# Loading x a second time with pixels first, and moving each tile's outer row differences to GpSimd

**Trace summary.** The page is one execution under the profiler, slowest core; times in us unless marked ns, Lnnn a source line. Parts: engine busy times, 40 slices in busy tenths (PEclk is TensorE's granted clock), DMA queues, the critical chain, the costliest instruction groups (busy, mean ns, idle before and its releaser), DMA issues.

```text
span 1717.8 us, 27558 instructions
## 1 busy us (share of the span) xinstructions
PE 1686.3 (98%) x9852; PEld 1430.2 (83%) x9852; DVE 1514.1 (88%) x2233; ACT 1256.9 (73%) x2022; POOL 78.8 (5%) x93
## 2 busy tenths in 40 slices
PE   7997999999999999999999999999999999999998
PEld 6776888888888888888888888888888888888765
DVE  6867899999999988998989989999898989988997
ACT  2666777878888788887888878887888667664442
POOL 1000000100000000000000000000000000000000
PEclk9999999999999999999999999999999999999999
DMA  7744477756767657766667758666567555654786
GB/s 301 246 134 140 135 222 231 215 177 229 211 207 219 203 191 235 215 207 191 208 212 224 215 163 251 211 208 210 172 219 214 166 151 180 176 158 146 206 237 167
DMA packets 68724, 343.62 MB, mean 200 GB/s; under 512 B 7664, under 2 KB 12016, under 8 KB 44272
## 3 DMA queue, kind: packets, MB, share of 16 engines
q1 hardware_dynamic: 58944, 275.60, 45.5%
q0 software_dynamic: 9072, 66.06, 19.3%
q10 hardware_dynamic: 576, 0.20, 0.0%
HBM read 207.62 MB, written 133.17 MB: 198 GB/s over the span
## 4 chain that ended last, share of the span: by engine, by line
PE 93%; DVE 5%; issue 1%; DMA 1%; ACT 1%; DVEq 0%; POOL 0%; ACTq 0%; POOLq 0%
PE conv_ps L625 15%; PE conv_ps L627 14%; PE conv_ps L626 14%; PE gram_ps L738 12%; PE gram_ps L766 7%; PE wide_ps L715 6%; PE wide_ps L708 6%; PE wide_ps L625 3%; PE wide_ps L627 3%; PE wide_ps L626 3%; PE conv_ps L680 2%; PE wide_ps L698 2%; PE gram_ps L771 1%; PE conv_ps L642 1%; PE conv_ps L854 1%
## 5 line engine op out<-in xcount | busy, mean ns | idle before, releaser
L625 PE MATMUL conv_ps<-win_hi,wc_hi 128*128 128x512 f32 x1104 | 464.9, 421 | 0.0
L627 PE MATMUL conv_ps<-win_hi,wc_lo 128*128 128x512 f32 x1104 | 441.2, 400 | 0.0
L626 PE MATMUL conv_ps<-win_lo,wc_hi 128*128 128x512 f32 x1104 | 440.7, 399 | 0.0
L910 ACT ACTIVATE xt<-wide_ps 128x512 f32<-128x512 f32 x256 | 152.0, 594 | 209.0 <-PE wide_ps L708 208.0
L738 PEld LDWEIGHTS gram_ps<-xt,et 128*128 128x128 f32 x2048 | 248.3, 192 | 13.2 <-issue 2.9
L738 PE MATMUL gram_ps<-xt,et 128*128 128x129 f32 x2048 | 251.2, 275 | 2.4 <-ACT et L913 2.0
L627 PEld LDWEIGHTS conv_ps<-win_hi,wc_lo 128*128 128x128 f32 x1104 | 208.6, 189 | 53.3
L625 PEld LDWEIGHTS conv_ps<-win_hi,wc_hi 128*128 128x128 f32 x1104 | 208.5, 189 | 42.4 <-issue 1.9
L626 PEld LDWEIGHTS conv_ps<-win_lo,wc_hi 128*128 128x128 f32 x1104 | 208.6, 189 | 42.2 <-issue 1.9
L945 ACT ACTIVATE win_hi<-points 128x1024 fp32r<-128x1024 f32 x184 | 195.7, 1064 | 44.5 <-DVE points L1285 35.0
L1290 DVE TENSOR_TENSOR win_lo<-points,win_hi 128x1024 fp32r<-128x1024 f32 x184 | 223.9, 1217 | 4.1 <-ACT win_hi L945 4.0
(11 more groups left out here) (195 smaller groups left out, 2578.7 us busy)
## 6 DMA issues: line engine op xcount, KB each, us to landing
x_ring<-in_x SPq DMA_DIRECT2D x128, 512.0 KB, 5.0
out<-far_sum SPq DMA_DIRECT2D x63, 1024.0 KB, 4.1
out<-stage POOLq DMA_DIRECT2D x63, 1024.0 KB, 11.8
x_pair<-in_x SPq DMA_DIRECT2D x114, 512.0 KB, 5.5
x_tile<-in_x SPq DMA_DIRECT2D x48, 1152.0 KB, 5.6
x_tile<-in_x SPq DMA_DIRECT2D x16, 1088.0 KB, 5.0
x_tile<-in_x SPq DMA_DIRECT2D x4, 512.0 KB, 12.1
points<-in_x SPq DMA_DIRECT2D x3, 512.0 KB, 9.5
```

The costliest lines, as they stand in the source:

```text
L625: pe.matmul(ps_out, w_hi, m_hi, start=start, stop=False)
L626: pe.matmul(ps_out, w_hi, m_lo, start=False, stop=False)
L627: return pe.matmul(ps_out, w_lo, m_hi, start=False, stop=stop)
L910: act.activation(xt[:, s % 2, SUB * h:SUB * (h + 1), 1:GRAM], xt_ps.rearrange("n (s c) -> n s c", c=CH), ACT.Identity).then_inc(xt_ready, 1)
```

**Old kernel.**

- median of 3 runs: 1720.03 us (1719.11 to 1720.61)
- the profiled execution's own time: 1719.56 us
- its span, from the first to the last instruction: 1717.8 us
- mean granted TensorE clock: 0.993 of full
- busy: TensorE, VectorE, ScalarE, GpSimd: 98%, 88%, 73%, 5%
- moved by DMA: 343.62 MB, 200 GB/s over the span

**Reference program.**

```python
x = x + conv1x1_attention(_gn(x))        # layer 0
x = x + conv3x3(_gn(x), L1_conv_weight)  # layer 1
# conv1x1_attention: qkv = w_qkv x; k = softmax(k over pixels);
#   context = k v^T per head; out = w_out (context^T q) + b_out
# _gn: group norm, 32 groups, eps 1e-5; x: (8, 128, 128, 128) fp32
```

**Patch.** A second input, `x_turned`, holds x with pixels first, a column of ones ahead of the channels, one contiguous 128 x 8 x 129 array per block; it is laid out ahead of the launch. SyncE loads it straight into `xt`, which has three buffers in place of two (`TURNED`). The transposes of x, their evictions and semaphores are gone; the transposes of the exponential use the two PSUM banks in turn. A ring buffer is loaded again after the key product four blocks before. `load_turned(s + 3)` comes behind `split_low(s)` in the order of events, and waits for the gram product and the low part of block s. The head takes ten blocks in place of eight, the last one and a half of whose sums stand behind the variance's product, and half a block between the mean's and the variance's. `outer` moves to GpSimd's queue with a further wait, for `near_taken` of the tile before. Five 128 x 128 temporaries of the chain move into `native_win`, and the memset of the ones is dropped, so nine constants are waited for and not ten.

```diff
+TURNED = 3
-HEAD_BLOCKS = 8
+HEAD_BLOCKS = 10
@@ first_step_events
-    out = [("load_tile", 0), ("load_tile", 1)]
+    out = [("load_turned", 2), ("load_tile", 0), ("load_tile", 1), ("load_turned", 0), ("load_turned", 1)]
...
+        out += [("load_turned", b - 1 + TURNED)] if b else []
         out += [("turn", b, 1), ("evict", b, 1)]
@@ step_events
-        out += [("split_high", s), ("add_gram", s), ("split_low", s)]
+        out += [("split_high", s), ("add_gram", s), ("split_low", s), ("load_turned", s + TURNED)]
@@ build
+        chain_sb, a_full, a_rows, second = (native_win[:, 1, 0, n, 1:1 + CH] for n in range(QUADS))
+        form = native_win[:, 1, 1, 0, 1:1 + CH]
-        xt = sb("xt", [128, 2, 2 * SUB, GRAM])
+        xt = sb("xt", [128, TURNED, 2 * SUB, GRAM])
-        xt_ps, et_ps = wide_ps[:, 2, :], wide_ps[:, 3, :]
+        et_banks = (wide_ps[:, 2, :], wide_ps[:, 3, :])
@@ sync
+            def load_turned(s):
+                if s < 2:
+                    sp.wait_ge(cov_done, 1)
+                elif s >= TURNED:
+                    sp.wait_ge(gram_done, s - TURNED + 1)
+                    if not in_head(*divmod(s - TURNED, BLOCKS)):
+                        sp.wait_ge(part_low_ready, splits(s - TURNED))
+                q, b = divmod(s, BLOCKS)
+                sp.dma_start(xt[:, s % TURNED, :, :], x_turned[q, b]).then_inc(turned_loaded[s % TURNED], 16)
...
-                            sp.wait_ge(xt_done, 2 * (at[0] - RING) + 2)
+                            sp.wait_ge(key_done, at[0] - RING + 1)
@@ tensor
             def turn(s, h):
                 n = 2 * s + h
-                if n:
-                    pe.wait_ge(xt_ready, n)
+                pe.wait_ge(exp_ready, s + 1)
+                if n >= 2:
+                    pe.wait_ge(et_ready, n - 1)
                 for i in range(SUB):
-                    last = pe.transpose(xt_ps[:, i * 128:(i + 1) * 128],
-                                        x_ring[:, s % RING, h * HALF + i * 128:h * HALF + (i + 1) * 128], ident[:, :])
-                last.then_inc(xt_done, 1)
-                pe.wait_ge(exp_ready, s + 1)
-                if n:
-                    pe.wait_ge(et_ready, n)
-                for i in range(SUB):
-                    last = pe.transpose(et_ps[:, i * 128:(i + 1) * 128],
+                    last = pe.transpose(et_banks[h][:, i * 128:(i + 1) * 128],
@@ gram_product
+                pe.wait_ge(turned_loaded[s % TURNED], 16 * (s // TURNED + 1))
                 for h in range(2):
-                    pe.wait_ge(xt_ready, 2 * s + h + 1)
                     pe.wait_ge(et_ready, 2 * s + h + 1)
@@ head
-                if n:
-                    head_moments(n - 1)
-            head_moments(HEAD_BLOCKS - 1)
+                if 1 <= n < HEAD_BLOCKS - 1:
+                    head_moments(n - 1, 0)
+                    head_moments(n - 1, 1)
...
             column(MEAN, gmat[:, :], moments[:, 0:1]).then_inc(mean_done, 1)
+            head_moments(HEAD_BLOCKS - 2, 0)
             pe.wait_ge(var_in_ready, 1)
             column(VAR, gmat[:, :], var_in[:, :]).then_inc(var_done, 1)
+            head_moments(HEAD_BLOCKS - 2, 1)
+            for h in range(2):
+                head_moments(HEAD_BLOCKS - 1, h)
@@ scalar, evict
-                act.wait_ge(xt_done, n + 1)
-                act.activation(xt[:, s % 2, SUB * h:SUB * (h + 1), 1:GRAM], xt_ps.rearrange("n (s c) -> n s c", c=CH),
-                               ACT.Identity).then_inc(xt_ready, 1)
@@ from vector to gpsimd
+            def outer(t):
+                pool.wait_ge(tile_loaded[t % 2], tile_value(t))
+                if t:
+                    pool.wait_ge(points_ready, PAIRS * t)
+                    pool.wait_ge(near_taken, t)
+                above = x_tile[:, t % 2, 0:TILE_ROWS, :].rearrange("c (t r) w -> c r t w", r=4)
+                below = x_tile[:, t % 2, 2:2 + TILE_ROWS, :].rearrange("c (t r) w -> c r t w", r=4)
+                pool.tensor_tensor(diffs[:, 0:4:3], above[:, 0:4:3], below[:, 0:4:3], ALU.subtract).then_inc(outer_ready, 1)
@@ kernel
+    turned = np.ones((IMAGES, BLOCKS, 128, 2 * SUB, GRAM), np.float32)
+    turned[..., 1:] = x.reshape(IMAGES, CH, BLOCKS, 2 * SUB, 128).transpose(0, 2, 4, 3, 1)
```

More of the change, by code:

```diff
@@ L176, in first_step_events @@
         out += FIRST_TILE.get((0, b), [])
-    out += [("gram", BLOCKS - 1), ("add_gram", BLOCKS - 1), ("split_low", BLOCKS - 1), ("fold", 0, 0), ("pivot", 2)]
+    out += [("gram", BLOCKS - 1), ("add_gram", BLOCKS - 1), ("split_low", BLOCKS - 1),
+            ("load_turned", BLOCKS - 1 + TURNED), ("fold", 0, 0), ("pivot", 2)]
     return out
@@ L267, in step_events, with build @@
     return out
-def build(nc, x, w_key, w_value, w_query, w_out, b_out, w_top, w_middle, w_bottom, identity, group_mean, head_mask, out):
+def build(nc, x, x_turned, w_key, w_value, w_query, w_out, b_out, w_top, w_middle, w_bottom, identity, group_mean, head_mask, out):
     f32, f32r = mybir.dt.float32, mybir.dt.float32r
@@ L429, in build @@
         alpha_ready = sem("alpha_ready")
-        xt_done = sem("xt_done")
+        turned_loaded = [sem(f"turned_loaded{n}") for n in range(TURNED)]
         et_done = sem("et_done")
-        xt_ready = sem("xt_ready")
         et_ready = sem("et_ready")
@@ L475, in build @@
         stage_added = [sem(f"stage_added{n}") for n in range(2)]
-        CONSTANTS = 10
+        CONSTANTS = 9
         def rows(ap):
@@ L849, in head_turn, with head_moments @@
                     last.then_inc(head_turned, 1)
-            def head_moments(n):
-                pe.wait_ge(head_moved, 2 * n + 2)
-                for i in range(2 * SUB):
+            def head_moments(n, h):
+                pe.wait_ge(head_moved, 2 * n + h + 1)
+                for i in range(SUB * h, SUB * (h + 1)):
                     last = pe.matmul(head_cov_ps, xt[:, n % 2, i, 1:GRAM], xt[:, n % 2, i, 1:GRAM],
                                      start=(n == 0 and i == 0), stop=(n == HEAD_BLOCKS - 1 and i == 2 * SUB - 1))
-                last.then_inc(cov_done if n == HEAD_BLOCKS - 1 else head_summed, 1)
+                if h:
+                    last.then_inc(cov_done if n == HEAD_BLOCKS - 1 else head_summed, 1)
             pe.wait_ge(ident_loaded, 16)
@@ L1242, in differences @@
                 dve.tensor_tensor(diffs[:, 1:3], lower[:, 0:2], lower[:, 2:4], ALU.subtract).then_inc(differences_ready, 1)
-            def outer(t):
-                dve.wait_ge(tile_loaded[t % 2], tile_value(t))
-                if t:
-                    dve.wait_ge(points_ready, PAIRS * t)
-                above = x_tile[:, t % 2, 0:TILE_ROWS, :].rearrange("c (t r) w -> c r t w", r=4)
-                below = x_tile[:, t % 2, 2:2 + TILE_ROWS, :].rearrange("c (t r) w -> c r t w", r=4)
-                dve.tensor_tensor(diffs[:, 0:4:3], above[:, 0:4:3], below[:, 0:4:3], ALU.subtract).then_inc(outer_ready, 1)
             def window_free(t, pair):
@@ L1344, in step @@
             def step(q):
-                tile_work = {"differences": differences, "outer": outer, "far": far, "weighted": weigh, "near": near, "ends": ends, "low": low,
+                tile_work = {"differences": differences, "far": far, "weighted": weigh, "near": near, "ends": ends, "low": low,
                              "far_sums": far_sums, "near_sums": near_sums, "origin": origin, "edge": edge,
@@ L1402, in _ @@
                 for what, *at in step_events(q):
-                    if what == "root":
+                    if what == "outer":
+                        outer(at[0])
+                    elif what == "root":
                         pool.wait_ge(var1_ready, at[0] + 1)
@@ L1430 @@
     w_rows = np.ascontiguousarray(w_rows).reshape(KSIZE, CH, KSIZE * CH)
+    turned = np.ones((IMAGES, BLOCKS, 128, 2 * SUB, GRAM), np.float32)
+    turned[..., 1:] = x.reshape(IMAGES, CH, BLOCKS, 2 * SUB, 128).transpose(0, 2, 4, 3, 1)
     arrays = {
         "x": x.reshape(IMAGES, CH, PIXELS),
+        "x_turned": turned,
         "w_key": np.ascontiguousarray(w_qkv[CH:2 * CH].T),
```

33 lines of the change are left out of this document (13 added, 20 removed).

**Predicted.** TensorE, busy 98% of the span, was taken as the bound. Terms: 1717.8 - 95.9 + 5 - 9 + 1.7 - 4 = 1615.6 us, 1617.4 with 1.8 around the span; forecast 1618 us, range 1605.5 to 1645.

**Effect.** Run time went down by 4.4%.

The changed kernel takes 1643.98 us (median of 4 runs, 1641.45 to 1645.77) against 1720.32 us (4 runs) of the kernel before: a ratio of 0.9555, 95% interval 0.9538 to 0.9571. It is 76 us faster where 102 were forecast: inside the range, 1 us under its top of 1645, and 26 us above the number. The profiled execution took 1645.77 us with a span of 1643.9.

What follows compares the result with a forecast made beforehand.

Steps and rivals of the forecast that it cites:

- Rival A: Main stage: GpSimd's reading and VectorE's two-input instructions exclude each other, VectorE becomes the bound; +49 us, 1667 us, chance 0.12.
- Rival B: Main stage: the turns of x hid the exponential's chain, so half of the 0.88 us per block stays; 1666 us, chance 0.05.
- Turning x: Main stage, 180 to 1590 us: dropping the transposes of x saves 0.88 us in each of 109 blocks, -95.9 us.
- I allow +5 for waits that appear on TensorE (bounds 0 and +20): Main stage: with VectorE needing 93% of the time left, new waits on TensorE cost +5 us, bounds 0 and +20.
- Rival C: Same exclusion with a far longer GpSimd instruction: break-even at 6.9 us, 1792 us if it takes 8; chance 0.04.
- Last stage: From 1590 us on: no x to turn; VectorE's 15.3 idle us take in any exclusion, so nothing charged.
- Image 0: Blocks 1 to 15, 43 to 138 us: shorter blocks and the moved product save 9 us, bounds +2 and -15.
- I take 4.95 us per block: Image 0: nine blocks take 4.95 us each instead of 5.45, -4.5 us of the image's -9.
- Image 1, blocks 0 to 2: 138 to 180 us: 2.6 us less TensorE work and fewer ScalarE evictions to wait for, -4 us, bounds 0 and -7.
- Head: Mean's product +1.7 us, sums behind the variance +0.8, first key product at full clock -0.8: together +1.7, 0 to +2.5.
- Loads: 68 MB more: DMA engines work 19.8, at most 22.1, of 24.1 us per main-stage tile; no time charged.
- rival D: Main stage: the DMA engines bind, needing over 24 us per tile; 1672 us if one us more than TensorE's; chance 0.04.

Runs made afterwards that it cites:

- e3: The changed kernel with GpSimd's outer difference waiting for the same tile's near points instead of near_sb: 1623.61 us, ratio 0.9428 to the kernel before.
- e1: The changed kernel with the outer differences back on VectorE in their old place: 1635.52 us, ratio 0.9496 to the kernel before.
- e4: The changed kernel with three GpSimd memsets, which read nothing, in place of each outer difference: 1623.39 us, ratio 0.9428 to the kernel before.
- e5: e3 with the x_turned loads of blocks 3 to 15 of image 0 cut to one subblock of eight: 1620.83 us, ratio 0.9417.
- e6: e3 with only the first of the two x_pair statistics for each block of image 1: 1619.42 us, ratio 0.9407.

**Why the prediction was right, and where its sizes were off.**

The time lies in the range, but close to its top, which had been set to take in part of rivals A and B. Two of the signs named for being wrong came: a two-input instruction held behind GpSimd, and blocks of image 0 at 5.3 us or more. TensorE's idle time in the main stage was to be 8 us at most and was 19.6. So the main term was right, and that the errors of the others stayed inside the range owes something to its width.

*Turning x*: right, mechanism and size, where nothing holds VectorE. With the exclusion out of the way (e3), images 2 to 7 take 1151.6 us against 1235.2, 0.87 us less for each of 96 blocks, where 0.88 was read from four transposes. With the outer differences on VectorE (e1) it is 0.78. The exponential is not among the seven longest of TensorE's waits from 160 us on. Rival B had no part in the main stage.

*"I allow +5 for waits that appear on TensorE (bounds 0 and +20)"*: this is the step that missed most. Without this term images 1 to 7 were to lose 99.9 us (95.9 and 4) and they lost 75.5, so 24 us came where 5 were allowed. Of these, 18 are the exclusion (1359.8 against e3's 1341.95). The other 6 are there in e3 too, nearly all in image 1, which got 9.7 us shorter where 15.4 had been reckoned; the missing part of the -4 below is among them. The exclusion had been described under rival A, with the free stretch and the 24 tiles of 55 that have it, and was priced as a sum over VectorE's time of the whole stage: as long as VectorE's total stays under TensorE's, nothing is lost. VectorE's total did stay under (1238.5 of 1338 us, 93%, as forecast). The loss comes from place. Averaged over images 2 to 6, the distance of the maxima shrinks from the changed kernel to e3 by 0.7 us in block 1, 1.8 in block 2 and 0.3 in block 3, and by next to nothing from block 4 on. These are the blocks in which TensorE takes VectorE's small results of the chain one by one, so 2.2 us on VectorE became 1.9 us on TensorE. The Trainium skill, SBUF — State Buffer, "Who interferes with whom", has a VectorE instruction with two SBUF inputs contend with a GpSimd instruction that reads SBUF, and not with one that only writes it. The 2.88 us of L1275 and e4's 0.69 beside the memsets agree with it.

*Rival A* had the right mechanism, at 49 us, with VectorE as the bound; what came was 18, a good third of that, without VectorE becoming the bound. Rival C did not come: GpSimd's instruction is 2.39 us long by itself, where 2.7 was taken, and far under the 6.9 of its break-even. The estimate of 2.3 us from the GPSIMD Engine Reference of the Trainium skill, section 3.1, agrees with that.

*Last stage*: charged nothing, on the grounds that the exclusion would fall into VectorE's 15 idle us. It cost 1.85 us (e3: -0.5). A tile there is 14.08 us long (13.64 before), from L1270 at 1590.34 to L1270 at 1604.42, with GpSimd's difference at 1590.95 and a held L1275 of 2.78 us at 1591.59 in it.

*Image 0*: -9 forecast, within bounds of +2 and -15; together with the head (+1.7) it should have been -7.3 and was -0.2. The step "I take 4.95 us per block" failed, and with it, for this image, the step that the loads of x_pair "have a block or more in hand". The chain of 4.6 us and the DMA price per byte were weighed one at a time as the pace of a block; but the maximum stands behind a transfer and two statistics on VectorE, and e5 and e6 show that each of them holds a part of the pace; how their sum with the chain comes about is read from the trace and not shown in the times. The waits of VectorE for x_pair rose from 3.2 to 8.4 us between 43 and 100 us. The chain shows itself only in the blocks without statistics, at 4.6 us. The upper bound of 5.8 us a block, the present share of DMA time per byte, came close (5.7), but the transfers alone do not set the pace: with most of the new bytes gone (e5) the time fell by only 2.9 us.

*Image 1, blocks 0 to 2*: the -4 (bounds 0 and -7) did not come. From image 0's softmax reciprocal to the fifth maximum of image 1, which covers the stage, it took 44.5 us before, 43.6 in the changed kernel, and 43.3 and 44.9 in the two profiles of e3's kernel. From 138 to 182 us TensorE's waits for ScalarE's evictions fell from 3.6 to 1.0 us, as the step had it. But a wait of 2.4 us for VectorE's native_win (L1203) appeared, and the granted clock fell from 0.88 to 0.84, so TensorE was busy 35.0 us with fewer instructions where it had been 34.7. Which of these kept the saving back was not tried.

*Head*: the mean's product came at 30.03 us, 1.2 us later and not 1.7; the first key product ended 1.1 us later than before (35.99 against 34.92), inside the 0 to +2.5, and lasted 1.88 us, the length at full clock, as forecast.

*Loads*: right for the main stage. The x_turned loads land 3.7 us after their issue, the DMA share of the main stage is 0.79 where 19.8 of 24.1 us had been reckoned, and rival D stayed away: e3 loads the same bytes and has next to none of the waits.

The version to keep is e3's: 1623.6 us, a ratio of 0.9428 to before and 20 us under the change as made.

**What to carry to other kernels.**

Work moved to GpSimd that reads SBUF has to be given a start and not only a place: release it where VectorE is about to run instructions that read PSUM, and look at the two engines' timelines side by side to find such a stretch. Price an exclusion where a third engine waits for a short instruction of VectorE, not by VectorE's sum over the stage. And when one engine's work is removed from a stretch in which several have little room, add up what stands ahead of the chain's next link (transfer, then statistics, then maximum) before a shorter block is believed.

**What the runs showed of the hardware that was not expected.**

- A held instruction is a longer record, not a gap: L1275 shows 2.88 us and no idle time ahead of it, L1407 up to 4.33 us in place of 2.39. Busy shares of both engines are then too high: GpSimd's 183.0 us of differences hold 30 us of waiting.
- Only GpSimd's reading excludes a two-input instruction: three memsets of 0.955 us each (e4) left the near halves at 690 ns.
- A small one-input instruction was held too: the scaling of the key weights (wk_now, 128x128, from one table and one column) took 280 ns on average before, 938 after, and 726 beside e4's memsets. In e4 the cast behind it (wk_hi, 128x128, one input) was held as well, 978 ns in the median where it takes 228 in the changed kernel. Why the writes hold these two, and not the near halves, no run here took apart; e3 has the scaling held as well (985 ns), and its time shows no loss beside e4's.
